# Four ring slots for the coefficients, an early reload, and another order at the end of the first pass

## The diff under test

The ring has four slots (20 to 23), and unit u takes slot 22, 23, 20, 21, 22, 23, 20, 21. Slot 19, the fifth before, is no longer of the ring: its reload is issued right behind x's last channel, ahead of all coefficients, once channel 19 is used. Four units are issued at once, and units 4 to 7 wait for mixes of units 0 to 3. The layer 1 weights wait for the mixes of unit 5 (slot 23), where before they waited for those of unit 4. The last channel of x is loaded in two halves (before: three quarters and a quarter); TensorE does five of its pair's eight products with the first half and three with the second, back to back, and the column transform of the pair before comes behind them. The spectra of all pairs but the last four are taken in the loop, the mean square ahead of the last column transform, and the small product mrs is made by GpSimd and not by VectorE. VectorE turns units 4 to 7 later in its order.

```diff
@@ -157,25 +157,25 @@
 
 
 
-NS, NR = 24, 5
+NS, NR = 24, 4
 RING0 = NS - NR
-NKEPT = RING0
+NKEPT = RING0 - 1
 W_WIDTH = NJ * W
 W1_WIDTH = C * K1 * K1
 NSLOT = NS + 1
 
 NU = NB
-RING = [RING0 + n for n in (0, 1, 2, 3, 4, 0, 1, 2)]
+RING = [RING0 + n for n in (2, 3, 0, 1, 2, 3, 0, 1)]
 HEAD = NR
 W1_AT = (NS - 2) * W_WIDTH
 HALF = NP // 2
-TAKES = [0, HALF, NP - 1, NP]
+TAKES = [0, HALF, NP - 4, NP]
 NSQ_D = C + 2
 NY = 6
 NGS = 2
 
 
-ORDER = [*range(C - NS, RING0), *range(NS, C), *range(C - NS), *range(RING0, NS)]
+ORDER = [*range(C - NS, NKEPT), *range(NS, C), *range(C - NS), *range(NKEPT, NS)]
 
 
 def transfers(c):
@@ -184,7 +184,7 @@
 
 
 SLOT = [c % NS for c in ORDER[:NKEPT]]
-SLOT += [RING0 + n for n in range(NR)] + [NS]
+SLOT += [NKEPT] + [RING0 + n for n in range(NR)] + [NS]
 SLOT += SLOT[:C - len(SLOT)]
 
 
@@ -395,6 +395,10 @@
 
             return 2 * unit_of(b, f) + b % 2 + 1
 
+        def units_mixed(slots):
+
+            return 2 * (max(u for u in range(NU) if RING[u] in slots) + 1)
+
         def w0_parts(u):
 
             return 2 if u < HEAD else 1
@@ -435,7 +439,7 @@
                 if c < C - 1:
                     sp.dma_start(xbuf(c % NS), xv[c]).then_inc(s_x[c % NS], 16)
                 else:
-                    for n, part in enumerate((slice(0, 3 * W), slice(3 * W, 4 * W))):
+                    for n, part in enumerate((slice(0, 2 * W), slice(2 * W, 4 * W))):
                         sp.dma_start(xbuf(c % NS)[:, part], xv[c][:, part]).then_inc(s_last[n], 16)
 
             def load_again(q):
@@ -443,8 +447,12 @@
                 before = [stores(n) for n in range(q) if SLOT[n] == slot]
                 if before:
                     sp.wait_ge(s_out[slot], 16 * sum(before))
+                elif slot < RING0:
+                    sp.wait_ge(s_fa, slot // 2 + 1)
+                    sp.wait_ge(s_sqa, 2 * (slot // 2 + 1))
+                    sp.wait_ge(s_sqd, 2 * (slot // 2 + 1))
                 elif slot < NS - 2:
-                    sp.wait_ge(s_mix, 2 * (NR + slot - RING0 + 1))
+                    sp.wait_ge(s_mix, units_mixed([slot]))
                 elif slot < NS:
                     sp.wait_ge(s_l1, 3)
                 else:
@@ -458,6 +466,7 @@
             sp.dma_start(proj_in[0:C, :], proj).then_inc(s_proj, 16)
             for c in range(2, C):
                 load_x(c)
+            load_again(NKEPT)
             used = (NS - 1) // 2 + 1
             sp.wait_ge(s_fa, used)
             sp.wait_ge(s_sqa, 2 * used)
@@ -469,12 +478,12 @@
             for u in range(HEAD, NU):
                 sp.wait_ge(s_mix, 2 * (max(n for n in range(u) if RING[n] == RING[u]) + 1))
                 load_w0(sp, u)
-            sp.wait_ge(s_mix, 2 * NR)
+            sp.wait_ge(s_mix, units_mixed([NS - 2, NS - 1]))
             load_w1(sp, (0, 2, 1, 3))
             sp.wait_ge(s_lx, 1)
             sp.wait_ge(s_xt, 1)
             sp.dma_start(row_inv[:, :], table[:, NCONST:NTABLE]).then_inc(s_inv, 16)
-            for q in range(NKEPT, C):
+            for q in range(NKEPT + 1, C):
                 load_again(q)
 
         @block.tensor
@@ -501,13 +510,11 @@
                 if part == 0:
                     pe.wait_ge(s_rows, s - 1)
                     pe.wait_ge(*loaded(2 * s))
-                    pe.wait_ge(*loaded(2 * s + 1, half=0))
-                    for j in range(NJ):
-                        for i in range(2 if j < NJ - 1 else 1):
-                            row_part(s, i, j)
-                else:
-                    pe.wait_ge(*loaded(2 * s + 1, half=1))
-                    row_part(s, 1, NJ - 1).then_inc(s_fa, 1)
+                pe.wait_ge(*loaded(2 * s + 1, half=part))
+                for i, j in (((0, 0), (1, 0), (0, 1), (1, 1), (0, 2)), ((1, 2), (0, 3), (1, 3)))[part]:
+                    last = row_part(s, i, j)
+                if part:
+                    last.then_inc(s_fa, 1)
 
             def turn_rows(s):
                 last_pair = s == NP - 1
@@ -571,10 +578,13 @@
                                      view(zall, at, [[K0, n], [0, 2]]), start=False, stop=True,
                                      skip_group_check=True).then_inc(s_take, 1)
 
-            def moments():
+            def mean_square():
                 pe.wait_ge(s_projs, 5)
+                pe.wait_ge(s_wide, 1)
+                nc.tensor.matmul(t0[:, EX2:EX2 + 1], sq_wide, con("share"), start=True, stop=True)
+
+            def mean():
                 pe.wait_ge(s_wide, 2)
-                nc.tensor.matmul(t0[:, EX2:EX2 + 1], sq_wide, con("share"), start=True, stop=True)
                 nc.tensor.matmul(t0[:, MEAN:MEAN + 1], dc_wide, con("mean"), start=True, stop=True)\
                     .then_inc(s_mom, 1)
 
@@ -718,16 +728,18 @@
                     turn_proj()
                 if s == HALF + 1:
                     take(0)
+                if s == TAKES[2]:
+                    take(1)
             turn_rows(NP - 2)
-            last_row_transform(NP - 1, 0)
+            for part in range(2):
+                last_row_transform(NP - 1, part)
             col_transform(NP - 2)
-            last_row_transform(NP - 1, 1)
-            take(1, (0,))
             turn_rows(NP - 1)
-            take(1, (1,))
+            mean_square()
             col_transform(NP - 1)
-            moments()
-            take(2)
+            take(2, (0,))
+            mean()
+            take(2, (1,))
             own_spectra(0)
             for g in range(NB // 2):
                 for f in range(2):
@@ -866,13 +878,14 @@
                     projections()
                 if s == HALF + 1:
                     copy_spectra(0)
+                if s == TAKES[2] + 1:
+                    copy_spectra(1)
             s = NP - 1
             copy_cols(s - 1)
+            copy_last_rows(s)
             copy_halves(s - 1)
-            copy_last_rows(s)
             copy_last_cols(s)
             copy_halves(s)
-            copy_spectra(1)
             copy_spectra(2)
             act.wait_ge(s_xsel, 1)
             energy(0, 0, NB).then_inc(s_ex, 1)
@@ -967,8 +980,6 @@
 
             def first_scaled():
 
-                dve.wait_ge(s_rs, 2)
-                nc.vector.tensor_scalar(mrs[:, :], con("block"), sv[:, 7:8], None, ALU.mult).then_inc(s_mrs, 1)
                 dve.wait_ge(s_mrs, 1)
                 dve.wait_ge(s_xt, 1)
                 dve.wait_ge(s_take, 3)
@@ -1015,15 +1026,19 @@
             turn_w0(1)
             turn_w0(2)
             turn_w0(3)
-            turn_w0(4)
             for b in range(NB):
                 turn_products(b)
                 if b == 3:
                     dve.wait_ge(s_totx, 1)
                     nc.vector.scalar_tensor_tensor(sv[:, 6:7], t0[:, TOTX:TOTX + 1], -1.0, sv[:, 4:5], ALU.mult,
                                                    ALU.add).then_inc(s_base, 1)
-                if b % 2 and b < 6:
-                    turn_w0(5 + b // 2)
+                if b == 1:
+                    turn_w0(4)
+                elif b == 3:
+                    turn_w0(5)
+                elif b == 5:
+                    turn_w0(6)
+                    turn_w0(7)
             nc.vector.memset(csb[64:64 + L1_ROWS, 384:1024], 0.0).then_inc(s_blank, 1)
             dve.wait_ge(s_tot, 1)
             dve.wait_ge(s_base, 1)
@@ -1080,6 +1095,8 @@
             pool.wait_ge(s_rs, 1)
             pool.wait_ge(s_var, 4)
             nc.gpsimd.tensor_tensor(sv[:, 7:8], sv[:, 5:6], expo[:, :], ALU.pow).then_inc(s_rs, 1)
+            pool.wait_ge(s_rs, 2)
+            nc.gpsimd.tensor_scalar(mrs[:, :], con("block"), sv[:, 7:8], None, ALU.mult).then_inc(s_mrs, 1)
             pool.wait_ge(s_take, 3)
             pool.wait_ge(s_wide, 2)
             pool.wait_ge(s_mrs, 1)
```

## The computation

```python
def _gn(v, G=16, eps=1e-5):            # mean and variance over 2 channels x 512 x 512
    ...
    return ((g - m) / jnp.sqrt(s + eps)).reshape(v.shape)

# layer 0, x is (8, 32, 512, 512) f32
Wc = jnp.einsum('or,rijc->oijc', proj, coeff_real) + 1j * jnp.einsum('or,rijc->oijc', proj, coeff_imag)
x_ft = jnp.fft.rfftn(x, axes=(-2, -1))
out_modes = jnp.einsum('bcij,oijc->boij', x_ft[:, :, :32, :32], Wc)
x = x + irfftn(out_modes in the low 32 x 32 modes)          # of _gn(x)
# layer 1, of the new x
lo = jnp.einsum('bixy,ioxy->boxy', x_ft[:, :, :12, :12], w1)
hi = jnp.einsum('bixy,ioxy->boxy', x_ft[:, :, -12:, :12], w2)
x = x + irfft2(lo and hi in their modes)                    # of _gn(x)
```

## Baseline

| what | value |
| --- | --- |
| median of three runs | 302.9 us (302.56 to 303.43) |
| profiled execution, span of the slowest core | 295.7 us |
| spans of the eight cores | 287.1 to 295.7 us |
| busy: PE, DVE, ACT, POOL | 79%, 59%, 30%, 5% |
| moved by DMA | 93.55 MB, 316 GB/s over the span |
| loads (q1) and stores (q10), share of 16 engines | 65.1%, 32.4% |
| chain that ended last | DMA 27%, DVE 20%, issue 17%, PE 15%, SyncE's queue 10% |

### Profiler output for the unedited kernel

How to read it: one execution, slowest core, us unless ns; L and a number is a source line. 1 busy time by engine, 2 the same in 40 slices (tenths; PEclk the granted TensorE clock), 3 DMA queues, 4 the chain that set the end, 5 groups by cost and what they waited for, 6 DMA issues and landing times.

```text
span 295.7 us, 3817 instructions; the slowest of 8 cores (287.1 to 295.7 us)
## 1 busy us (share of the span) xinstructions
PE 232.1 (79%) x1394; PEld 120.9 (41%) x1394; DVE 173.3 (59%) x274; ACT 88.0 (30%) x181; POOL 13.7 (5%) x40
## 2 busy tenths in 40 slices
PE   0539988889999789798888999999999999980000
PEld 0113434333544335654463455545545554550000
DVE  0324333434333364796734799999999999992000
ACT  1333756653576642102232211211121121110000
POOL 0000000000000000367000000000000000000000
PEclk9998999998999999899968999999999999997555
DMA  7999999999999999999997999999999999999993
GB/s 207 302 339 354 334 320 347 341 340 346 330 350 340 319 276 265 265 255 272 255 324 277 331 334 267 335 315 337 335 316 372 359 350 342 356 350 351 355 354 140
DMA packets 14273, 93.55 MB, mean 316 GB/s; under 512 B 2352, under 2 KB 2480, under 8 KB 3632
## 3 DMA queue, kind: packets, MB, share of 16 engines
q1 hardware_dynamic: 9360, 59.77, 65.1%
q10 hardware_dynamic: 4896, 33.56, 32.4%
HBM read 59.76 MB, written 33.55 MB: 316 GB/s over the span
## 4 chain that ended last, share of the span: by engine, by line
DMA 27%; DVE 20%; issue 17%; PE 15%; SPq 10%; ACT 1%; DVEq 0%
DMA xres<-in_x_dram 24%; DVE xres L1060 15%; SPq L436 9%; PE pa L484 4%; DMA xres<-n_L_conv_coeff_real_dram 3%; DVE gs L1052 2%; PE pa L552 1%; PE pb L536 1%; PE pb L614 1%; PE pb L653 1%; PE t L706 1%; PE m L672 1%; DVE const L1060 1%; PE pb L525 1%; PE pa L672 0%
## 5 line engine op out<-in xcount | busy, mean ns | idle before, releaser
L484 PE MATMUL pa<-xres,const 128*64 128x512 f32 x256 | 67.1, 641 | 23.8 <-DMA xres<-in_x_dram 23.8
L926 DVE SCALAR_TENSOR_TENSOR junk_d<-xres 128x1024 bf16<-128x1024 f32 x34 | 41.7, 1225 | 71.0 <-DMA xres<-in_x_dram 70.3
L775 ACT ACTIVATE gs<-pb 128x512 fp32r<-128x512 f32 x32 | 19.4, 607 | 83.6 <-PE m L707 30.9
L484 PEld LDWEIGHTS pa<-xres,const 128*64 128x64 f32 x256 | 17.7, 142 | 49.0 <-issue 48.5
L692 PE MATMUL pb<-spec,zall 112*32 112x512 f32 x256 | 35.7, 631 | 0.7 <-issue 0.7
L784 ACT ACTIVATE junk_a<-xres 128x1024 bf16<-128x1024 f32 x30 | 31.6, 1054 | 6.7 <-DMA xres<-in_x_dram 6.3
L1060 DVE TENSOR_TENSOR xres<-t,xres 128x512 f32<-128x512 f32 x42 | 27.0, 684 | 1.2 <-PE t L707 0.9
L1060 DVE TENSOR_TENSOR xres<-m,xres 128x512 f32<-128x512 f32 x42 | 27.0, 683 | 0.3
L1060 DVE TENSOR_TENSOR xres<-pa,xres 128x512 f32<-128x512 f32 x40 | 25.7, 684 | 0.3
L1052 DVE TENSOR_TENSOR gs<-pb,gs 64x512 fp32r<-64x512 f32 x32 | 22.2, 695 | 2.9 <-ACT gs L775 1.9
L989 DVE STREAM_TRANSPOSE xres<-xres 128x1024 f32<-128x1024 f32 x16 | 18.8, 1220 | 6.6 <-DMA xres<-n_L_conv_coeff_real_dram 3.5
(11 more groups left out here) (128 smaller groups left out, 191.7 us busy)
## 6 DMA issues: line engine op xcount, KB each, us to landing
xres<-in_x_dram SPq DMA_DIRECT2D x43, 1024.0 KB, 32.1
out_dram<-xres ACTq DMA_DIRECT2D x29, 1024.0 KB, 28.8
xres<-n_L_conv_coeff_real_dram SPq DMA_DIRECT2D x24, 128.0 KB, 16.6
xres<-n_L_conv_coeff_imag_dram SPq DMA_DIRECT2D x16, 128.0 KB, 17.5
xres<-n_L_conv_coeff_imag_dram SPq DMA_DIRECT2D x8, 256.0 KB, 6.7
out_dram<-xres ACTq DMA_DIRECT2D x4, 512.0 KB, 6.1
xres<-in_L_conv_w_real_dram SPq DMA_DIRECT2D x4, 288.0 KB, 8.0
xres<-in_L_conv_w_imag_dram SPq DMA_DIRECT2D x4, 288.0 KB, 9.3
```

The costliest lines, as they stand in the source:

```text
L484: return nc.tensor.matmul(fa[s % 2][64 * i:64 * i + 64, :], con("row_dft", 64 * j, 64), xres[:, at:at + W], start=(j == 0), stop=(j == NJ ...
L775: return nc.scalar.activation(dst, src, ACT.Copy, scale=scale)
L926: nc.vector.scalar_tensor_tensor(junk_d[:, :].bitcast(BF16), xs, 1.0, xs, ALU.mult, ALU.mult, accum_out=sq[:, col:col + 1]).then_inc(s_sqd, 1)
```

## Measured

Change in run time: +1.4%.

The changed kernel took 306.42 us (median of four runs, 304.55 to 308.89) where the kernel before took 303.16 us on the same chip. The ratio is 1.0136 with a 95% interval of 1.0092 to 1.0180: slower by 1.4%, which is clear of 1 and less than 2%. Every ratio here is estimated from the single runs of the two kernels, without those in the chip's slower state, and so isn't the quotient of the two medians; these are 3.3 us, or 1.1%, apart. The profiled execution has a span of 302.1 us on its slowest core, against 295.7 us before.

A forecast was written before the change was run, and what follows sets the result against it. The prediction took the DMA engines to bound the kernel: 302.9 us plus 2.7 for the larger hole gives 305.6, less 0.4 for a stage that catches up part, so 305.2 us, range 301.8 to 307.0.

The forecast's parts named there:

- the direction: Whole kernel: slower, chance 0.68, against 0.18 for faster and 0.14 for the same.
- What bounds the kernel: Whole kernel: DMA engines bound it; only bytes, unchanged with 13 reloads either way, and holes count.
- The price of the early reload: Ahead of all eight coefficient units: 1.05 MB at 351 to 426 GB/s makes every unit land 2.5 to 3.0 us later.
- The work queued ahead of layer 1's end drains at the same moment as before: Before the second pass: layer 1 ends 2.5 to 3 us later, queued work doesn't, so the hole grows by as much.
- The four slots are refilled in time: Coefficient ring: four slots should still be refilled in time, since a unit is issued some 10 us before it lands.
- A part of the delay is caught up, 0.4 us: Middle stage: it catches up part of the delay, so 0.4 us is taken off the sum of 305.6 us.
- What sets layer 1: Middle stage: the last coefficient unit, landing at 144.46 us before the change, sets layer 1's third product; transfers limit the stage.
- The shorter chain at the end of the first pass is off the path: Last channel to first mix: perhaps 3 us shorter, but off the path, as DVE then waits for units.
- The other side: Middle stage: mixing sets the pace and starts earlier, layer 1 ends 2 us sooner, the hole closes: 301.0 us; faster 0.18.

The follow-up runs named there:

- the four kernels on the second chip: Changed kernel with the reload late, 298.92 us, or behind unit 3, 301.93; kernel before with only the new end, 298.26, or only four slots and early reload, 302.95.

## Review

### Why the direction was right and the size too small

**The main cause: one reload of 1.05 MB stands ahead of the coefficient units in SyncE's one queue of loads, so layer 1 ends late, and the DMA engines run out of work while two slots wait for it.** (A reload is a channel of x fetched again for the second pass, a unit is one of the eight 1 MB pieces of layer 0's coefficients, and the third product of layer 1 is the last that reads the layer 1 weights, for whose slots two reloads wait.) In the changed kernel the third product begins 5.7 us later (162.1 against 156.3 us, medians of eight cores), the DMA engines are idle 5.4 us up to 174 us instead of 2.4, and the kernel is 1.4% slower. With the reload put back behind the layer 1 weights, and all the rest of the change kept, the third product began at 156.5 us, the idle time was 2.3 us, and the kernel was 0.3% slower than before (298.92 against 298.28 us, on a second chip). With all transfers in their old order, the new end of the first pass, and TensorE delayed ahead of layer 1, the third product began at 162.2 us and the kernel was 1.5% slower (303.63 against 298.63 us, on a third chip). That closes the chain from both sides.

**What bounds the kernel: right.** The prediction said that DMA time bounds it, and that only bytes and holes count. Bytes are the same (93.55 MB in both), and the stores drain at 349 to 351 GB/s in both. Over the four kernels on the second chip, the time followed the idle time up to 174 us: 1.4 us idle and 298.26 us, 2.3 and 298.92, 4.7 and 301.93, 6.0 and 302.95.

**The price of the early reload: mis-sized, and this is the step that failed.** The prediction took 2.5 to 3.0 us for it, from stretches in which only x is loaded or stored (351 to 426 GB/s). But the reload runs where coefficients run: at 111 to 114 us the changed kernel moved 246 GB/s at a DMA share of 1.03, and before the change a stretch of the units moved 281 GB/s at 1.04. At 246 GB/s a megabyte takes an estimated 1.05 MB / 246 GB/s = 4.3 us. Measured were 5.8 us for unit 0 (turned at 119.7 against 113.9 us, medians) and 5.7 us for the third product. The landing times in the two traces, as medians of the eight cores, divide the 5.8 us: the last part of x landed 1.1 us later (111.0 against 109.9 us), and from there to the landing of unit 0 it took 8.6 us with the reload between them (which landed at 116.1 us) and 3.9 us without.

**The work queued ahead of layer 1's end drains at the same moment as before: wrong.** Since nothing reloads slot 19 late any more, two reloads and not three stand ready behind the layer 1 weights. Yet the last of these landed at 162.8 us before and at 164.9 us in the changed kernel (medians), 2.1 us later. So of the 5.7 us by which layer 1 is late only a part is idle time, 3.0 us. The prediction had the hole grow by 2.7 us. That these lie so close is luck: the lateness of layer 1 was taken too small by half, and the queued work, taken to end when it did before, ended 2.1 us later and covered a part of it.

**The four slots are refilled in time: wrong.** The prediction counted on a unit being issued some 10 us ahead of its landing. Unit 4, which needs unit 0's slot, was issued at 128.03 us on the slowest core, when the queue was nearly dry: the DMA share was 0.70 at 126 to 129 us, a hole of 0.9 us, and units 3 and 4 are 5.7 us apart where the later ones are 4.4 us. Where the reload stands doesn't decide this. By the medians of the cores unit 4 was issued 2.5 us before unit 3 had landed (127.6 and 130.1 us), with four slots and the reload late 3.3 us before (121.6 and 124.9 us), but with five slots and the new end the first refill was issued 8.2 us before the last unit of the first round had landed (120.6 and 128.8 us). With the reload late the share on the slowest core was 0.70 as well, at 120 to 123 us; the median of the cores was 0.92 there, and 0.76 in the changed kernel. So the four slots open the hole and the early reload goes with a deeper one. The cost is small: with four slots and the reload late the whole kernel lost 0.3%. The Trainium skill says in DMA: Bandwidth & Descriptors, section Anatomy of one DMA — SWDGE (gpsimd) path, that DMA engines don't wait on semaphores and that any such wait happens on the issuing sequencer; the trace agrees for these loads of SyncE, which was held for 14.8 us ahead of unit 4, and all that follows in its order with it.

**A part of the delay is caught up, 0.4 us: wrong.** As good as nothing was. Unit 0 is 5.8 us late, the last unit 5.3 us and the third product 5.7 us.

**What sets layer 1: right, the last unit.** From its turn to the third product it is 13.3 us before and 13.7 us in the changed kernel, so what lies behind the units accounts for about 0.4 us of the 5.7. TensorE's granted clock was lower in the changed kernel (0.50 of full speed, 1.2 GHz, at 126 to 129 us, where it was 0.86 before), but up to the last unit VectorE waited for transfers (2.04 us for that one), and what the clock cost behind it is within these 0.4 us. The change also issues the layer 1 weights one unit later. Layer 1's first product waited for them on three of eight cores before (1.2 to 1.4 us) and on one in the changed kernel (0.5 us), so they aren't what made it late.

**The shorter chain at the end of the first pass is off the path: right, but the first mix was not earlier.** Alone, the new end brings the first mix 2.6 us forward (119.4 against 122.0 us, from one chip to another) and the time doesn't move (ratio 0.9995). In the full change it doesn't even do that. VectorE does its instructions in the order of the program, which has the turn of unit 0's first half ahead of the means; it stood 6.52 us on unit 0, and the column means, ready at about 117 us, waited behind it until 121.16 us. The first mix came at 125.6 us, 3.6 us later than before.

**The other side, that early mixing would close the hole, fell** for the same reason: the units land later, and mixing can't begin before them. Even with the new end alone, where nothing stands ahead of the units, the first mix came 2.6 us sooner and the third product only 0.9 us. The queue is what counts. The Trainium skill, DMA: Bandwidth & Descriptors, section Queues, rings and completion order, says that each DMA engine consumes the descriptors of its ring in order. The runs agree: the reload ahead of unit 0 delays unit 0, the reload behind unit 3 delays unit 4 (VectorE waited 6.69 us for it), and both delay the end of layer 1, to 162.1 and 160.1 us against 156.5 us with the reload last.

So 2.3 us were forecast, and the medians of the runs are 3.3 us apart; by the ratio it is 1.4% of 302.9 us, 4.1 us (0.9% to 1.8%). The mechanism, a hole that grows because the units land later, is the one the runs show. The price of the reload was too small by half, by a rate taken from the wrong stretch; a hole ahead of unit 4 and the later end of the queued work weren't seen.

Two things stay open. Why x's last part landed 1.1 us later, and why the reload took longer than the 4.3 us estimated, was not measured. And whether four slots with the reload late cost anything in time against five isn't settled: the ratios 1.0032 and 0.9995 have overlapping intervals.

### What to carry to other kernels

A kernel whose DMA engines are always busy still has an order of transfers that matters: a transfer that can wait, put ahead of one that a chain of compute waits for, moves the chain's end by something like its full duration: here 5.7 us with the transfer ahead of unit 0 and 3.6 us with it behind unit 3 (160.1 against 156.5 us), for a transfer estimated at 4.3 us. If slots are freed by that chain, the queue runs dry later, and that is where the time is lost. Keep what nobody waits for as the filler of the moment at which everything else is blocked: here three reloads stood ready behind the chain's inputs before the change, and two after it. Price a transfer at the rate of the stretch in which it will run, not at the best rate in the trace.

### What the runs showed of the hardware

A full DMA share says little about the rate. From 129 to 144 us, where nearly all that moves is coefficient units (16 or 32 partitions to a transfer, 8 KB each), the medians of the eight cores were 246 to 271 GB/s at a share of 0.99 to 1.04 in the seven kernels. On the slowest cores the stores at the end moved 349 to 351 GB/s at 1.01, and loads of x with little else up to 415 and 426 GB/s at 1.00 and 1.01 in single stretches of 3 us, though only 320 to 354 GB/s in the slices of the first pass (the 3rd to the 13th of the page before).

The same kernel differs by more between chips than the change is worth: the kernel before took 303.16 us on the first chip, 298.28 us on the second and 298.63 us on the third. Only ratios within one chip can be compared.

With TensorE delayed ahead of layer 1, 7.5 us of added idle time (8.9 against 1.4 us with the new end alone) cost only 5.0 us, so idle time by itself isn't the measure. The bytes moved up to 174 us are the better one: against the new end alone (54.4 MB) the other kernels of the second and third chips were 0.4, 1.6, 2.2 and 2.3 MB behind, and 0.7, 3.7, 4.7 and 5.0 us slower (the last against the kernel before on its own chip), about 2 us to the megabyte in each. Why the run with the most idle time had moved as much as the others wasn't looked for.
